# Scales of the first two weight slices spread over the partitions by TensorE instead of through DRAM

## The chip, the cores and the metric

The kernel runs on the 8 cores of one Trainium2 chip (two dies of four cores). Each core works alone on two of the sixteen sequences with its own copy of the weights; there is no traffic between cores. The metric is the device time of one launch in microseconds, which the slowest core sets.

Each core has five engines that run side by side and meet at semaphores: PE (TensorE, matmuls, PEld its weight loads), DVE (VectorE), ACT (ScalarE), POOL (GpSimd) and SP (SyncE, which here issues every DMA). Each engine works its own list of instructions strictly in order.

## The reference

One transformer block on `x` of 16 sequences x 256 tokens x 256 channels. A layer norm feeds an attention of 16 heads and, in parallel, a gated feed-forward net whose weights are stored as 4-bit codes with one scale per 32 weights:

```python
xn = _layernorm(x)
# attention: causal softmax, rope on q and k (x * [sin, cos])
qkv = xn @ qkv_w.T + qkv_b;  q, k = _rope(q), _rope(k)
att = softmax(where(causal, q @ k.T / 4, -inf)) @ v;  a = att @ out_w.T + out_b
# feed-forward, 256 -> 2048 -> 256
def dequant(codes, scales):           # two codes per byte, table of 16 values
    return (LUT[idx].reshape(N, K // 32, 32) * scales[:, :, None]).reshape(N, K)
Wg, Wu, Wd = dequant(gate...), dequant(up...), dequant(down...)
f = (gelu(xn @ Wg.T) * (xn @ Wu.T)) @ Wd.T
return x + a + f
```

## The kernel before

**Precision.** Each fp32 operand is split into a high and a low fp16 half, and a product is three matmuls (high x high, high x low, low x high). `three` (L760, matmul at L764) does this for two halves of 128 input channels, so six matmuls a product. Its line stands for the projections of q, k, v (weights in `w_space`) and for gate and up (weights in `W`).

**Feed-forward.** The 6144 columns of gate, up and down weights are cut into 12 slices of 512. For slice s, DVE takes the codes apart (`code_bits` L570, two instructions, and `code_values` L580) and multiplies them with the high and the low half of the scales (`high_of_weights` L585, `low_of_weights` L591) into `W`. The gate and up weights of hidden tile n lie in slice n // 2. PE then does `gate(n)`, `up(n)` for 16 tiles; ACT does the gelu (L441); DVE multiplies gelu and up (`hidden`, L644); ACT and POOL split the product into halves (L446, L378).

**Scales before.** A scale is needed on 16 partitions alike, for its 32 weights are 16 partitions of two codes. The scales come in as 96 rows (8 groups of 16 partitions x 12 slices) of 512. ACT and POOL split them (L478 to L481, L364), two DMAs write them to a DRAM workspace (L302), and for each slice a DMA reads the row of a group back to its partitions (`load_scales`, L260). The tile `scale` has four slots.

**Attention.** q and k are projected (`project_qk`), DVE adds the bias and multiplies the rope (`rope`, L600), ACT and POOL or DVE split them (`qk_high`, `qk_low`; POOL L368 and L373, DVE L607 `low_of_first_q`), two DMAs store them to DRAM (`store_stack`, L265) and twelve load them back for each sequence (`load_stack`, L275), rearranged by head. `scores(u)` (L835, masked at L843) runs behind the gate of tile n = u + 3, and DVE takes the row maxima (`row_max`, L625), two for each u. `scores(u)` waits for all but the last maximum of the step before. After the 16 tiles come the shifted scores, exponentials, values and the down projection.

**The start.** SP issues the loads in a written order: x of the first sequence, x of the second, the scales, the weights of q and k together, the fp16 identity, codes, biases, the weights of v. PE keeps itself busy with 13 matmuls on zeros (L965), transposes x (L782), projects q and k of the first sequence, v of the first, q and k of the second, v of the second, and goes over to `gate(0)`, which waits for slice 0 of `W` in both halves.

**What sets the order.** There is no scheduler: each engine's list is written out by hand. DVE makes the first slices between the ropes; the list from the first rope to the first `hidden` stands in L692 to L728. SP's list stands in L290 to L345.

Of the kernel before, what the change touches and what calls it, by code (L numbers as in the profile page):

```python
# [7 lines left out]
F32 = mybir.dt.float32  # L8
# [9 lines left out]
P = 128  # L18
# [35 lines left out]
SCALE_SLOTS = 4  # L54
INTER_RING = 6
WARM = 13
# [8 lines left out]
def build(nc, x, qkv_wT, qkv_b, v_b, out_wT, out_b, codes, scales, emb, masks, id_f32, id_f16, out):  # L65
    ctx = ExitStack()
    with ctx:
# [3 lines left out]
        def sem(name):  # L71
# [27 lines left out]
        mask_sb = sb("mask_sb", [P, T + P], F32)  # L99
        mask_q_sb, mask_k_sb = mask_sb[:, P:T], mask_sb[:, T:]  # L100
# [5 lines left out]
        idh = sb("idh", [P, P], F16)  # L106

# [45 lines left out]
        idh_in, idf_in, bias_in, const_in, wqk_loaded, wv_loaded, wo_loaded, scales_in, ob_in = (  # L153
            sem("idh_in"), sem("idf_in"), sem("bias_in"), sem("const_in"), sem("wqk_loaded"), sem("wv_loaded"),
# [14 lines left out]
        scale_split = sem("scale_split")  # L169
# [26 lines left out]
        block = ctx.enter_context(nc.Block())  # L196

# [45 lines left out]
        def _(sp):  # L243
# [52 lines left out]
            sp.dma_start(qb[:, :], qkv_b).then_inc(bias_in, 16)  # L296
            sp.dma_start(emb_sb[:, :], emb).then_inc(bias_in, 16)
# [8 lines left out]
            sp.dma_start(mask_sb[:, :], masks).then_inc(const_in, 16)  # L306
# [11 lines left out]
            load_scales(3)  # L318
# [30 lines left out]
        def _(pool):  # L349
# [40 lines left out]
            rstd_of_x(0)  # L390
            split_scales()
            low_of_x(1)
            rstd_of_x(1)
            low_of_x(2)
# [26 lines left out]
        def _(act):  # L421
# [60 lines left out]
            act.wait_ge(wqk_loaded, 16)  # L482
            high_of_wqkv(0, wqk_high)
            high_of_wqkv(1, wqk_high)
            for group in range(2):
                for part in range(2):
                    keep_xT(group, part)
            act.wait_ge(wv_loaded, 16)
            high_of_wqkv(2, wv_high)
            keep_xT(2, 0)  # L490
            keep_xT(2, 1)
            high_of_qk(0)
            high_of_qk(1)
# [605 lines left out]
```

## Time and profile before

| | us |
|---|---|
| median of 2 runs (122.36 to 124.47) | 123.42 |
| profiled execution | 123.36 |
| its span, slowest core (core 7) | 121.6 |
| spans of the 8 cores | 118.4 to 121.6 |
| around the span (123.36 - 121.6) | 1.76 |

| engine, slowest core | busy us | share |
|---|---|---|
| PE | 107.3 | 88% |
| DVE | 91.3 | 75% |
| ACT | 49.0 | 40% |
| POOL | 40.0 | 33% |

The span runs from the first to the last instruction of a core. Busy PE is not PE at its peak: matmuls are pipelined, and in some stretches the granted clock is half. The page was taken on core 7; the views of the trace can be asked of each core, and all times in them count from the start of that core's span.

### The profile page before, as it was taken

Reading aid. Unit: us, or ns where it says so; the run is one execution under the profiler, and the core shown is the slowest. Engines: PE = TensorE matmul, PEld = TensorE weight load, DVE = VectorE, ACT = ScalarE, POOL = GpSimd, SP = SyncE. Lnnn points to the kernel's source line nnn. Section 1 sums busy time; section 2 is a strip of 40 time slices with the busy share of each in tenths; the row PEclk is TensorE's granted clock in tenths of the full one; section 3 lists DMA queues with packets and bytes.
Section 4 is the critical chain, followed back from the end, with each engine's and each line's share of the span. In section 5 each row is a group of like instructions: output and inputs, shape, how many; then the busy total and the mean of one; then the engine's idle time right before and its main releaser. Section 6 shows DMA issues by size and latency. Waiting matters only on the chain.

```text
span 121.6 us, 2257 instructions; the slowest of 8 cores (118.4 to 121.6 us)
## 1 busy us (share of the span) xinstructions
PE 107.3 (88%) x850; PEld 61.3 (50%) x850; DVE 91.3 (75%) x185; ACT 49.0 (40%) x87; POOL 40.0 (33%) x37
## 2 busy tenths in 40 slices
PE   6909996079999699999999969997999999999991
PEld 2307885023444344444444424454655566989980
DVE  5646994899972999999999999999889952203042
ACT  4068253001333434233243514397747881431210
POOL 7744504600343054544434917525000000302200
PEclk9995999756999999999999999999999999999999
DMA  3996766843337925599603693000000000000022
GB/s 91 174 300 221 177 105 147 268 154 105 88 53 218 336 66 138 117 204 238 159 11 94 91 257 88 0 3 5 5 0 5 0 0 0 0 5 0 0 83 95
DMA packets 10707, 12.47 MB, mean 103 GB/s; under 512 B 1384, under 2 KB 6440, under 8 KB 10696
## 3 DMA queue, kind: packets, MB, share of 16 engines
q1 hardware_dynamic: 10696, 12.33, 40.3%
q8 instruction: 7, 0.11, 0.4%
q14 instruction: 4, 0.03, 0.2%
HBM read 10.32 MB, written 1.97 MB: 101 GB/s over the span
## 4 chain that ended last, share of the span: by engine, by line
PE 55%; DMA 17%; DVE 13%; SPq 6%; issue 3%; ACT 2%; POOL 1%; DVEq 0%
PE bank L764 23%; PE bank L945 16%; DMA scale<-ws_scales 6%; DMA stack<-qk_space 6%; DMA w_space<-in_qkv_wT 5%; SPq L275 5%; PE bank L894 4%; DVE bits L570 4%; PE bank L843 3%; PE bank L835 3%; PE bank L874 3%; DVE W L591 2%; PE bank L915 2%; DVE mx L625 2%; PE bank L899 1%
## 5 line engine op out<-in xcount | busy, mean ns | idle before, releaser
L764 PE MATMUL bank<-xT,W 128*128 128x512 f16 x192 | 45.8, 392 | 4.7 <-issue 4.7
L378 POOL TENSOR_TENSOR W<-inter,W 128x512 f16<-128x512 f32 x16 | 21.4, 1335 | 36.2 <-ACT W L446 36.2
L764 PEld LDWEIGHTS bank<-xT,W 128*128 128x128 f16 x192 | 19.1, 100 | 27.3 <-issue 8.0
L945 PE MATMUL bank<-W 128*128 128x256 f16 x192 | 24.7, 273 | 0.0
L441 ACT ACTIVATE gel<-bank 128x512 f32<-128x512 f32 x16 | 9.6, 598 | 36.3 <-PE bank L764 36.3
L945 PEld LDWEIGHTS bank<-W 128*128 128x128 f16 x192 | 17.6, 98 | 4.2 <-issue 1.9
L625 DVE TENSOR_REDUCE mx<-bank 128x2 f32<-128x512 f32 (+1 forms) x24 | 15.4, 681 | 0.0
L458 ACT ACTIVATE qk_space<-bank 128x512 f32<-128x512 f32 x24 | 13.1, 596 | 4.5 <-DVE bank L652 4.5
L585 DVE TENSOR_TENSOR W<-val,scale 128x1024 f16<-128x1024 f16 x12 | 9.5, 788 | 4.9 <-DMA scale<-ws_scales 4.8
L652 DVE TENSOR_TENSOR bank<-bank,mask_sb 128x256 f32<-128x256 f32 (+1 forms) x24 | 11.0, 512 | 1.8 <-PE bank L874 1.7
L570 DVE TENSOR_SCALAR bits<-code 128x512 int32<-128x512 int32 x24 | 12.1, 548 | 0.0
L382 POOL TENSOR_TENSOR w_space<-w_space 128x256 f16<-128x256 f32 x4 | 2.7, 670 | 27.1 <-ACT w_space L467 27.1
L446 ACT ACTIVATE W<-inter 128x512 f16<-128x512 f32 x16 | 10.0, 625 | 3.6 <-DVE inter L644 3.5
L644 DVE SCALAR_TENSOR_TENSOR inter<-bank,gel 128x512 f32<-128x512 f32 x16 | 10.9, 683 | 0.4 <-PE bank L764 0.3
L591 DVE TENSOR_TENSOR W<-val,scale 128x1024 f16<-128x1024 f16 x12 | 9.2, 764 | 0.0
L658 DVE RECIPROCAL rden<-bank 128x16 f32<-128x16 f32 x4 | 1.0, 258 | 10.2 <-PE bank L915 10.2
L580 DVE TENSOR_SCALAR val<-bits 128x1024 int16<-128x1024 int16 x12 | 8.3, 691 | 0.3
L965 PE MATMUL bank<-warm 128*128 128x512 f16 x14 | 5.7, 577 | 1.2 <-DVE warm L669 1.2
L764 PE MATMUL bank<-xT,w_space 128*128 128x128 f16 (+1 forms) x72 | 6.5, 256 | 0.2 <-ACT xT L430 0.2
L835 PE MATMUL bank<-ks,qs 48*128 48x128 f16 (+1 forms) x64 | 4.7, 246 | 1.9 <-DVE mx L625 1.9
L764 PEld LDWEIGHTS bank<-xT,w_space 128*128 128x128 f16 x72 | 5.8, 108 | 0.7 <-DVE w_space L561 0.4
L843 PE MATMUL bank<-tri,idb 128*128 128x256 bf16 (+1 forms) x24 | 5.6, 313 | 0.0
(69 smaller groups left out, 100.0 us busy)
## 6 DMA issues: line engine op xcount, KB each, us to landing
code<-in_codes SPq DMA_DIRECT2D x12, 256.0 KB, 7.0
scale<-ws_scales SPq DMA_DIRECT2D x12, 256.0 KB, 7.1
stack<-qk_space SPq DMA_DIRECT2D x4, 256.0 KB, 7.3
ks<-stack SPq DMA_DIRECT2D x12, 64.0 KB, 2.5
qs<-stack SPq DMA_DIRECT2D x12, 64.0 KB, 2.6
xs<-in_x SPq DMA_DIRECT2D x2, 256.0 KB, 3.1
w_space<-in_qkv_wT SPq DMA_DIRECT2D x1, 512.0 KB, 6.6
out<-res SPq DMA_DIRECT2D x4, 128.0 KB, 1.7
```

Source lines behind the costliest of these rows:

```text
L378: nc.gpsimd.tensor_tensor(inter16(n, 1), inter32(n), inter16(n, 0), ALU.subtract).then_inc(inter_low, 1)
L441: nc.scalar.activation(gel[:, n % 2, :], bG[n % 2][:, :], ACT.Gelu_apprx_tanh, scale=1.0 / WSF)\
L446: nc.scalar.activation(inter16(n, 0), inter32(n), ACT.Copy).then_inc(inter_high, 1)
L458: nc.scalar.activation(pT[:, n % PROBS, f, :], shifted_bank(m)[:, :], ACT.Exp, scale=D ** -0.5)\
L570: last = nc.vector.tensor_scalar(bits[:, nibble, :], code[:, s % CODE_SLOTS, :], up, 3, ALU.logical_shift_left, ALU.arith_shift_right)
L585: nc.vector.tensor_tensor(W[:, :, 0, slice_cols(s)], val[:, s % 2, :, :].bitcast(F16), scale[:, s % SCALE_SLOTS, 0, :].unsqueeze(1).broadc ...
L591: nc.vector.tensor_tensor(W[:, :, 1, slice_cols(s)], val[:, s % 2, :, :].bitcast(F16), scale[:, s % SCALE_SLOTS, 1, :].unsqueeze(1).broadc ...
L625: nc.vector.tensor_reduce(mx[:, b, qt, h:h + heads], s[:, :].rearrange("p (h k) -> p h k", h=heads), mybir.AxisListType.X, ALU.max).then_i ...
L644: nc.vector.scalar_tensor_tensor(out=inter[:, n % INTER_RING, :], in0=bU[n % 2][:, :], scalar=1.0 / WSF, in1=gel[:, n % 2, :], op0=ALU.mul ...
L652: nc.vector.tensor_tensor(s, s, mask_k_sb[:, :].unsqueeze(1).broadcast_to([P, heads, P]), ALU.add)\
L764: last = mm(dst, lhs(a, pl), rhs(a, pr), start=start and n == 0, stop=stop and n == len(terms) - 1, skip_group_check=True)
L945: last = mm(out_sums(s4, tail), inter16(n, pl)[:, s4 // 2, (s4 % 2) * P:(s4 % 2 + 1) * P], W[:, par, pr, cols], start=n == 0 and s4 % 2 == ...
```

## The change

Slices 0 and 1 no longer fetch their scales from DRAM. POOL builds, for each of the two, a selection matrix `pick` of 96 x 128 from the identity; PE multiplies it with the split scales `sc16` (96 x 512, high and low half apart: four matmuls in all) into PSUM banks, so that each of the 128 partitions gets the row of its group; ACT copies the four banks to `scale` (`keep_scale`). Slices 2 to 11 come through DRAM as before.

Around it the lists are written in a new order. SP loads the scales and the identity ahead of the second sequence's x, and the weights of q and of k by a DMA each; the scales of slice 3 are loaded ahead of the stores and loads of the q and k stack and no longer behind them. PE does 17 matmuls on zeros instead of 13, projects q and k of both sequences ahead of v of both. DVE makes slice 0 ahead of the second sequence's ropes. The bias scaling goes from DVE to POOL, two small casts (`tri`, `idb`) from DVE to ACT.

```diff
-WARM = 13
+WARM = 17
+        def scale_there(s):
+            if s < SPREAD:
+                return scale_kept, 2 * (s + 1)
+            return scale_in[s % SCALE_SLOTS], (s // SCALE_SLOTS + (s % SCALE_SLOTS >= SPREAD)) * 16
+        def spread_banks(s):
+            return (bProj[2:4], bV)[s]
@@ block.sync @@
             load_x(0)
+            sp.dma_start(sc[:, :], scales.rearrange("a (s n) -> (a s) n", n=SW)).then_inc(scales_in, 16)
+            sp.dma_start(idh[:, :], id_f16).then_inc(idh_in, 16)
             load_x(1)
-            sp.dma_start(sc[:, :], scales.rearrange("a (s n) -> (a s) n", n=SW)).then_inc(scales_in, 16)
-            sp.dma_start(wqkv_in[:, :, 0:2 * C], qkv_wT[:, :, 0:2 * C]).then_inc(wqk_loaded, 16)
-            sp.dma_start(idh[:, :], id_f16).then_inc(idh_in, 16)
+            for third in range(2):
+                cols = slice(third * C, (third + 1) * C)
+                sp.dma_start(wqkv_in[:, :, cols], qkv_wT[:, :, cols]).then_inc(wqk_loaded[third], 16)
...
-            load_scales(0)
-            load_scales(1)
             load_scales(2)
             load_codes(3)
+            load_scales(3)
             sp.wait_ge(qk_high, 1)
             store_stack(0, 0)
...
             load_stack(0, 1)
-            load_scales(3)
@@ block.gpsimd @@
             rstd_of_x(0)
+            pool.wait_ge(idh_in, 16)
+            for s in range(SPREAD):
+                rows = P // 16 * SLICES
+                nc.gpsimd.tensor_copy(pick[0:rows, s, :].rearrange("p (a k) -> p a k", k=16),
+                                      idh[0:rows, s:rows:SLICES].unsqueeze(2).broadcast_to([rows, P // 16, 16]))
             split_scales()
...
+            nc.gpsimd.tensor_scalar(qbs[:, :], qb[:, :], WSA, None, ALU.mult).then_inc(qb_scaled, 1)
@@ block.scalar @@
+            def keep_scale(s):
+                act.wait_ge(scale_spread, s + 1)
+                for part in range(2):
+                    nc.scalar.activation(scale[:, s, part, :], spread_banks(s)[part][:, :], ACT.Copy).then_inc(scale_kept, 1)
@@ block.vector @@
-            dve.wait_ge(idh_in, 16)
-            nc.vector.tensor_copy(tri[:, :], mask_q_sb).then_inc(tri_ready, 1)
-            nc.vector.tensor_copy(idb[:, :], idh[:, :]).then_inc(tri_ready, 1)
@@ block.tensor @@
+            def spread_scale(s):
+                if s == 0:
+                    pe.wait_ge(scale_split, 4)
+                rows = P // 16 * SLICES
+                pe.wait_ge(pick_ready, s + 1)
+                for part in range(2):
+                    last = mm(spread_banks(s)[part][:, :], pick[0:rows, s, :], sc16[:, part, :], start=True, stop=True)
+                last.then_inc(scale_spread, 1)
+            spread_scale(0)
             for pair in range(2):
...
+                if pair == 0:
+                    spread_scale(1)
             transpose_x(2, 1)
-            pe.wait_ge(wv_low, 1)
-            project_v(0)
-            project_v(1).then_inc(v_ready, 1)
             pe.wait_ge(xT_kept, 6)
+            pe.wait_ge(scale_kept, 2)
             for pair in range(2):
                 project_qk(2 * pair, slice(T, 2 * T), True)
                 project_qk(2 * pair + 1, slice(T, 2 * T), False).then_inc(proj_ready, 1)
-            project_v(2)
-            project_v(3).then_inc(v_ready, 1)
+            pe.wait_ge(wv_low, 1)
+            pe.wait_ge(scale_kept, 4)
+            for b in range(NB):
+                project_v(2 * b)
+                project_v(2 * b + 1).then_inc(v_ready, 1)
```

How the rows stand on **DVE**, from the first rope (L600, `qk_space` from a PSUM bank) to the first two slices of `W`. Before:

```order
L600 SCALAR_TENSOR_TENSOR qk_space<-bank,qbs,emb_sb 128x256 x2
L570 TENSOR_SCALAR bits<-code 128x512 x2
L600 SCALAR_TENSOR_TENSOR qk_space<-bank,qbs,emb_sb 128x256 x2
L580 TENSOR_SCALAR val<-bits 128x1024
L600 SCALAR_TENSOR_TENSOR qk_space<-bank,qbs,emb_sb 128x256 x4
L585 TENSOR_TENSOR W<-val,scale 128x2x512
L607 TENSOR_TENSOR qk_space<-qk_space 128x512
L591 TENSOR_TENSOR W<-val,scale 128x2x512
```

and with the change (L615 is `code_values`, L635 the rope, L596 the low half of the weights of v, L620 and L626 the two halves of `W`, L642 `low_of_first_q`):

```order
L615 TENSOR_SCALAR val<-bits 128x1024
L635 SCALAR_TENSOR_TENSOR qk_space<-bank,qbs,emb_sb 128x256 x2
L596 SCALAR_TENSOR_TENSOR w_space<-w_space 128x2x256
L635 SCALAR_TENSOR_TENSOR qk_space<-bank,qbs,emb_sb 128x256 x2
L620 TENSOR_TENSOR W<-val,scale 128x2x512
L626 TENSOR_TENSOR W<-val,scale 128x2x512
L642 TENSOR_TENSOR qk_space<-qk_space 128x512
L635 SCALAR_TENSOR_TENSOR qk_space<-bank,qbs,emb_sb 128x256 x4
```

Slice 0 of `W` moved ahead of the last four rope instructions and ahead of `low_of_first_q`; the codes of slice 0 are taken apart ahead of the first rope.

On **SP**, from the write of the scales to DRAM to the first loads of the stack. Before:

```order
L302 DMA ws_scales<-sc 8x12x1024 x2
L251 DMA code<-in_codes 128x512
L305 DMA vb<-in_v_b 128x256
L306 DMA mask_sb<-in_masks 128x384
L260 DMA scale<-ws_scales 128x1x1024 x3
L251 DMA code<-in_codes 128x512
L265 DMA stack<-qk_space 128x1024 x2
L275 DMA ks<-stack 16x8x256
```

and with the change:

```order
L318 DMA ws_scales<-sc 8x12x1024 x2
L265 DMA code<-in_codes 128x512
L321 DMA vb<-in_v_b 128x256
L322 DMA mask_sb<-in_masks 128x256
L274 DMA scale<-ws_scales 128x1x1024
L265 DMA code<-in_codes 128x512
L274 DMA scale<-ws_scales 128x1x1024
L279 DMA stack<-qk_space 128x1024 x2
```

Two loads of scales (slices 2 and 3) instead of three (0, 1 and 2) stand ahead of the stores of the stack; the load of slice 3 stood behind all twelve loads of the stack.

On **PE**, from the last transposes of x (L782, then L823) to the first scores (L835, then L876). Before:

```order
L782 MATMUL bank<-idh,x_space 128x128 x4
L764 MATMUL bank<-w_space,xT 128x256 x12
L764 MATMUL bank<-xT,w_space 128x256 x24
L764 MATMUL bank<-w_space,xT 128x256 x12
L764 MATMUL bank<-xT,W 128x512 x42
L835 MATMUL bank<-ks,qs 128x128 x8
```

and with the change:

```order
L823 MATMUL bank<-idh,x_space 128x128 x4
L795 MATMUL bank<-xT,w_space 128x256 x24
L795 MATMUL bank<-w_space,xT 128x256 x24
L795 MATMUL bank<-xT,W 128x512 x42
L876 MATMUL bank<-ks,qs 128x128 x8
```

The projections of v (`bank<-w_space,xT`) of both sequences now follow those of q and k; the 42 matmuls of gates and ups up to the first scores are the same.

## Rows read from the trace of the kernel before

**Rows 1.** First line of the page, core 7.

```profile
span 121.6 us, 2257 instructions; the slowest of 8 cores (118.4 to 121.6 us)
```

**Rows 2.** Chain of waits in order of time, core 7: start us, us, what.

```profile
31.86 6.91 DMA scale<-ws_scales
```

**Rows 3.** Timeline, core 7: start, length, engine, instruction, [idle before <- releaser].

```profile
15.16 1.85 SPq L260 DMA_DIRECT2D scale<-ws_scales  x3
...
21.83 1.94 DVE L585 TENSOR_TENSOR W<-val,scale 128x1024 f16<-128x1024 f16 x1 [1.89 <-DMA scale<-ws_scales]
...
25.07 11.33 PE L764 MATMUL bank<-xT,W 128*128 128x512 f16 x42 [4.74 <-issue]
...
38.80 0.69 DVE L585 TENSOR_TENSOR W<-val,scale 128x1024 f16<-128x1024 f16 x1 [2.89 <-DMA scale<-ws_scales]
...
40.84 0.39 PE L835 MATMUL bank<-ks,qs 48*128 48x256 f16 x4 [0.97 <-DVE mx L625]
```

**Rows 4.** Windows, core 7: stretch, us, PE busy (count), granted clock, DMA share, GB/s.

```profile
28.00:29.00 1.00, 1.00 (x4) 0.50 0.53 132
...
30.00:31.00 1.00, 1.00 (x6) 1.00 0.11 22
```

**Rows 5.** Timeline of core 0, the fastest core, same stage.

```profile
21.76 2.62 POOL L373 TENSOR_TENSOR qk_space<-qk_space 128x1024 f16<-128x1024 f32 x1 [1.78 <-ACT qk_space L435]
22.31 2.69 DVE L570 TENSOR_SCALAR bits<-code 128x512 int32<-128x512 int32 x2
22.50 6.64 PE L764 MATMUL bank<-xT,W 128*128 128x512 f16 x30 [1.51 <-issue]
...
26.44 0.69 DVE L591 TENSOR_TENSOR W<-val,scale 128x1024 f16<-128x1024 f16 x1
...
30.74 2.76 PE L764 MATMUL bank<-xT,W 128*128 128x512 f16 x12 [1.61 <-DVE inter L644]
...
33.56 1.53 DVE L580 TENSOR_SCALAR val<-bits 128x1024 int16<-128x1024 int16 x1
...
37.63 0.39 PE L835 MATMUL bank<-ks,qs 48*128 48x256 f16 x4 [0.67 <-DVE mx L625]
```

**Rows 6.** Spans of the cores and mean granted clock.

```profile
core 0: 118.4 us, clock 0.986
```

**Rows 7.** Groups by line and shape, core 7, 0 to 45 us: busy, mean ns.

```profile
L570 DVE TENSOR_SCALAR bits<-code 128x512 int32<-128x512 int32 x10 | 4.0, 441 | 0.0
L441 ACT ACTIVATE gel<-bank 128x512 f32<-128x512 f32 x6 | 3.6, 598 | 16.6 <-PE bank L764 16.6
L600 DVE SCALAR_TENSOR_TENSOR qk_space<-bank,qbs,emb_sb 128x256 f32<-128x256 f32 x8 | 3.5, 479 | 0.6 <-PE bank L764 0.4
L580 DVE TENSOR_SCALAR val<-bits 128x1024 int16<-128x1024 int16 x5 | 3.5, 692 | 0.1
L692 DVE TENSOR_SCALAR qbs<-qb 128x4 f32<-128x4 f32 x1 | 0.6, 631 | 0.0
```

**Rows 8.** DMA issues of the page: KB each, median us to landing.

```profile
xs<-in_x SPq DMA_DIRECT2D x2, 256.0 KB, 3.1
...
sc<-in_scales SPq DMA_DIRECT2D x1, 192.0 KB, 4.7
...
idh<-in_id_f SPq DMA_DIRECT2D x1, 32.0 KB, 6.0
```

**Rows 9.** Timeline, core 7, 0 to 15 us.

```profile
1.74 0.46 SPq L292 DMA_DIRECT2D sc<-in_scales  x1
...
10.64 1.07 POOL L352 TENSOR_TENSOR rstd<-vareps,minus_half 128x2 f32<-128x2 f32 x1 [1.15 <-DVE vareps L538]
...
11.74 1.74 DVE L543 TENSOR_SCALAR x_space<-xs,moments,rstd 128x256 f16<-128x256 f32 x4 [0.59 <-POOL rstd L352]
```

**Rows 10.** First load of the stack on core 7; first scores on core 1.

```profile
24.84 0.35 SPq L275 DMA_DIRECT2D ks<-stack  x1
...
35.81 0.40 PE L835 MATMUL bank<-ks,qs 48*128 48x128 f16 x8 [2.64 <-DMA ks<-stack]
```

More of the change, by code:

```diff
@@ L54 @@
 SCALE_SLOTS = 4
+SPREAD = 2
 INTER_RING = 6
-WARM = 13
+WARM = 17
 WARM_MORE = 1
@@ L98, in build @@
         emb_sb = sb("emb_sb", [P, T], F32)
-        mask_sb = sb("mask_sb", [P, T + P], F32)
-        mask_q_sb, mask_k_sb = mask_sb[:, P:T], mask_sb[:, T:]
+        mask_sb = sb("mask_sb", [P, 2 * P], F32)
+        mask_q_sb, mask_k_sb = mask_sb[:, 0:P], mask_sb[:, P:]
         tri = sb("tri", [P, P], BF16)
@@ L106, in build @@
         idh = sb("idh", [P, P], F16)
+        pick = sb("pick", [P, SPREAD, P], F16)
         qk_space = sb("qk_space", [P, PROBS * FILLS * 512], F32)
@@ L168, in build @@
             sem("qb_scaled"))
-        scale_split = sem("scale_split")
+        pick_ready = sem("pick_ready")
+        scale_split, scale_spread, scale_kept = sem("scale_split"), sem("scale_spread"), sem("scale_kept")
         stats_done, moments_ready, eps_added, rstd_ready, x_high, xT_ready, xT_kept = (
@@ L390, in _ @@
             rstd_of_x(0)
+            pool.wait_ge(idh_in, 16)
+            for s in range(SPREAD):
+                rows = P // 16 * SLICES
+                nc.gpsimd.tensor_copy(pick[0:rows, s, :].rearrange("p (a k) -> p a k", k=16),
+                                      idh[0:rows, s:rows:SLICES].unsqueeze(2).broadcast_to([rows, P // 16, 16]))\
+                    .then_inc(pick_ready, 1)
             split_scales()
@@ L393, in _ @@
             rstd_of_x(1)
+            pool.wait_ge(qb_in, 16)
+            nc.gpsimd.tensor_scalar(qbs[:, :], qb[:, :], WSA, None, ALU.mult).then_inc(qb_scaled, 1)
             low_of_x(2)
@@ L481, in _ @@
             nc.scalar.activation(sc16[:, 0, :], sc_high[:, :], ACT.Copy).then_inc(scale_split, 1)
-            act.wait_ge(wqk_loaded, 16)
+            act.wait_ge(wqk_loaded[0], 16)
             high_of_wqkv(0, wqk_high)
+            keep_xT(0, 0)
+            keep_xT(0, 1)
+            act.wait_ge(wqk_loaded[1], 16)
             high_of_wqkv(1, wqk_high)
-            for group in range(2):
-                for part in range(2):
-                    keep_xT(group, part)
+            keep_xT(1, 0)
+            keep_xT(1, 1)
+            keep_scale(0)
             act.wait_ge(wv_loaded, 16)
             high_of_wqkv(2, wv_high)
+            keep_scale(1)
             keep_xT(2, 0)
@@ L492, in _ @@
             high_of_qk(0)
+            act.wait_ge(const_in, 2 * 16)
+            nc.scalar.activation(tri[:, :], mask_q_sb, ACT.Copy).then_inc(tri_ready, 1)
+            nc.scalar.activation(idb[:, :], idh[:, :], ACT.Copy).then_inc(tri_ready, 1)
             high_of_qk(1)
@@ L683, in _ @@
             all_of_x(1)
+            moments_of_x(1)
             low_of_wqkv(0, wqk_high, 1, wqk_low)
-            moments_of_x(1)
             low_of_wqkv(1, wqk_high, 2, wqk_low)
@@ L689, in _ @@
                 all_of_x(tt)
-            low_of_wqkv(2, wv_high, 1, wv_low)
-            dve.wait_ge(bias_in, 2 * 16)
-            nc.vector.tensor_scalar(qbs[:, :], qb[:, :], WSA, None, ALU.mult).then_inc(qb_scaled, 1)
+            code_bits(0)
+            code_values(0)
+            dve.wait_ge(emb_in, 16)
             dve.wait_ge(qb_scaled, 1)
             rope(0, 0)
-            code_bits(0)
+            low_of_wqkv(2, wv_high, 1, wv_low)
             rope(0, 1)
-            code_values(0)
+            high_of_weights(0)
+            low_of_weights(0)
+            low_of_first_q()
             rope(1, 0)
             rope(1, 1)
-            high_of_weights(0)
-            low_of_first_q()
-            low_of_weights(0)
             code_bits(1)
```

13 lines of the change are left out of this document (7 added, 6 removed).

## The prediction, made before the changed kernel had run

> **What bounds the kernel now.** I read the page's first line for the slowest core [rows 1], then its chain of waits in order of time, then the timeline of that core between 15 and 41 us, the clock in the same stretch, and the same stage on the fastest core. The reader is to see one thing in each. In the chain, one piece of 6.9 us between 31.9 and 38.8 is a load of scales and nothing else [rows 2]. In the timeline, DVE waits twice for scales out of DRAM: 1.89 us ahead of slice 0, whose load was issued at 15.16, and 2.89 us ahead of slice 3 [rows 3]. Behind the first of them PE stands idle for 4.74 us, from 20.3 to 25.07, since `gate(0)` needs slice 0 [rows 3]. After this idle stretch the granted clock is 0.50, the level of 1.2 GHz, and it is back at 2.4 GHz only by 30 us [rows 4]: the 42 matmuls of 512 columns take 11.33 us [rows 3], where core 0 takes 6.64 for 30, so 9.3 for 42 [rows 5], a loss of 2.0 us. On core 0 the scales come earlier, PE idles 1.51 us and keeps its clock, and there DVE alone sets the pace: PE waits 1.61 us for DVE's `inter` at 30.74 and 0.67 us for its maxima at 37.63 [rows 5].
>
> The mark for the whole start is the first matmul of `scores(1)`: 40.84 on core 7 [rows 3], 37.63 on core 0 [rows 5]. From there to the end it is 121.6 - 40.84 = 80.76 on core 7 [rows 1, 3] and 118.4 - 37.63 = 80.77 on core 0 [rows 5, 6]. The rest of the kernel is rigid: what the start gains, the span gains. So the question is when `scores(1)` begins on the slowest core.
>
> **The change, part by part.**
>
> *Removed.* The two waits for scales, PE's 4.74 us of idle time and the 2.0 us at half clock. They overlap, and they only count down to what is late next, which is DVE's list. DVE also loses the bias scaling, 0.63 us [rows 7].
>
> *SP's new order.* The second sequence's x now stands behind the scales and the identity. Before, the scales were third in the queue and landed 4.7 us after 1.74, at 6.4 [rows 8, 9]. The same bytes and the 32 KB of the identity now stand ahead of the end of x, so I take 6.6. Issued at about 2.2, it cannot land ahead of 5.3, by its own 3.1 us, and lands at 8.2 by the identity's 6.0 us [rows 8]; both ends are kept. It matters, because DVE takes the statistics of the second sequence ahead of the passes over the first: seven passes of about 0.4 (four take 1.74 [rows 9]) bring it to 9.5, POOL's low half and its power of 1.07 us [rows 9] to 10.9, the four passes of 1.74 to 12.7. Before, they ended at 11.74 + 1.74 = 13.5 [rows 9]. The gain here is 0.8 us, where the landing leaves it.
>
> *DVE's list from 12.7.* Codes of slice 0 apart, 2 x 0.44 and 0.69, less overlap 1.4 [rows 7]: 14.1. First ropes 0.9 [rows 7]: 15.0. Low half of v's weights, about the 0.69 of a `W` half [rows 5]: 15.7. Second ropes: 16.6. Slice 0 of `W`, two halves of 0.69 less overlap, 1.3: 17.9, against 25.0 before, where `gate(0)` began right behind it [rows 3]. DVE no longer waits for scales there, for PE's four spreading matmuls and ACT's four copies lie earlier: a copy of a 128x512 bank costs about the gelu's 0.60 [rows 7], 2.4 us in all, the first pair around 11 to 12 us.
>
> `low_of_first_q` comes next, while POOL splits the first k. No row shows these two side by side. If DVE is not held, 0.6 us; if it is, it waits 1.1 us more, about half of POOL's 2.62 for twice the columns [rows 5]. The nearest rows are DVE's instructions during that POOL instruction: two of 0.44 took 2.69, ending when POOL had ended [rows 5], and a `W` half took 1.94 instead of 0.69 [rows 3]. I take held: 19.6. The GPSIMD Engine Reference of the Trainium skill (1. Specifications) says that POOL shares its SBUF interfaces with DVE, with contention where DVE runs in a 2-port mode or has two SBUF inputs; by it `low_of_first_q`, with two SBUF inputs, is held, which speaks against putting it there, and by a free DVE the sum below would be 1.1 us lower.
>
> Four ropes 1.8: 21.4. Codes of slice 1, 1.4: 22.8. Now POOL splits the second q and k, 2.1 to 2.6 us [rows 5], from about 22.6, behind ACT's split; slice 1 of `W` is held until 25.0 and done at 26.3. On core 0 it was done at 26.44 + 0.69 = 27.1, and `scores(1)` began 10.5 us later, in a stretch that DVE filled [rows 5]. The list behind slice 1 is the same but for two small casts that go to ACT, so `scores(1)` would begin at 26.3 + 10.5 = **36.8**. Where POOL holds neither this slice nor `low_of_first_q`, it is 34.0 by DVE.
>
> *PE's list.* Four spreading matmuls, at 0.22 us each [rows 5] or twice that at half clock, 0.9 to 1.8 us, stand between projections that wait for DVE. The projections ended at 25.07 - 4.74 = 20.3 [rows 3]; I put them at 21.2 (20.3 and 22.1 as ends). `gate(0)` follows at once; 42 matmuls of 0.22 end at 30.5 if nothing holds them. What is late next is `hidden(0)`: it stands behind slice 1, v and the codes of slice 2, as on core 0, so `up(2)` waits about 1.5 us. If ACT's copies make x of the second sequence late for PE, its ropes are late: they are needed at 19.6 and PE has the first of them at about 17, so 2 us are covered.
>
> *POOL's two copies to `pick`.* Not shown before; between nothing and the 1.07 of its power over 2 columns [rows 9], I take 0.4 each. They lie ahead of the split of the scales. Even 2.1 us put the split's end near 9, and PE's first spreading stands behind transposes that wait for 9.5. Cost nothing.
>
> *The stack.* Its first load was issued at 24.84 [rows 10]. One load of scales fewer stands in front of the stores, 1 to 1.5 us, so 23.5. The loads took until 35.81 on core 1, where PE waited 2.64 for the last of them [rows 10], 11 us or less. So `scores(0)` can begin by 31.5 to 34.5, and `scores(1)`, a masking and 12 matmuls later, 3.3 us, by 34.8 to 37.8. On most cores this lies under DVE's 36.8; on the worst it tops it.
>
> *Sum.* 36.8 and 0.4 for the slowest of eight (a choice; the 3.2 us between the cores' spans [rows 1] came mostly from the late scales and the clock) is 37.2. 37.2 + 80.8 = 118.0 us of span, and 1.76 around it (123.36 - 121.6): **119.7 us**, 3.6 less than the profiled execution. That execution lies at the median shown, 123.42. The forecast's own range is 118.6 to 120.9.
>
> **The rivals.**
>
> *DVE is freer than I take it* (0.17). POOL holds nothing, or x lands near 5.3. For: no row shows `low_of_first_q` held. Against: the two rows above. Then the stack and PE bound `scores(1)` near 35.0: 35.0 + 80.8 + 1.8 = 117.6.
>
> *The start is late all the same* (0.22). Either x lands towards 8.2, 1.6 us later, or PE is at half clock through the projections: 24 matmuls of 128 columns and the spreading then end about 1.2 us after the second ropes want them. For: PE does little between its zeros and the first projections, and lost its clock after an idle stretch before [rows 4]. Against: it idled 1.51 us on core 0 without loss [rows 5]. `scores(1)` at 38.4: 121.0; with both, 39.9 and 122.5.
>
> *The scales were not what holds PE* (0.05). If the copies wait so long in ACT's queue that slice 0 is ready no earlier than on core 0, the slowest core ends like core 0 or like core 7: 120.2 to 123.4. Against: nothing in ACT's queue ahead of them comes later than the weights of k, at about 9.
>
> *Slower* (0.04). PE stays at 1.2 GHz from `gate(0)` on. From 21.2, 54 matmuls of 0.22 and a masking of 0.7 reach `scores(1)` at 33.8; each at half clock adds 0.22. From the 32nd on it passes 40.84, and with all 54 it is 45.7, so 128 us. Against: on core 7 the clock was back after some five microseconds of dense matmuls [rows 3, 4]. TensorE: Matmul & The Clock Gate of the Trainium skill (Part 1) calls the throttled state the default one, which activity releases; by it dense gates come back to full clock, which the rows bear out.
>
> **How the numbers follow.** 2%, about what a measurement of this kernel tells from no change, is 2.5 us: faster means under 120.9. The forecast (0.52) gives nearly all its chance to faster, 0.50, the freer DVE 0.17, the late start 0.03 of its 0.22: 0.70. Within 2%: 0.02, 0.19 and 0.05, so 0.26. Slower: 0.04. The range goes from 117.3, the stack's bound on a good execution, to 121.6, inside the late start.
>
> **What would show it.** In the profile of the changed kernel: no wait of DVE for scales in slices 0, 1 and 3; `gate(0)` near 21 with under 1.5 us of PE idle ahead of it and full clock; slice 0 of `W` done near 18, slice 1 near 26; a DVE instruction of more than 1.5 us while POOL splits q and k; PE waiting for `inter` ahead of `up(2)`; the slowest `scores(1)` near 37; 80.8 us from there to the end. I am wrong if that last stretch changes, if PE waits for the stack on most cores, or if x of the second sequence lands well away from 6.6.

## The result, and the profile after

| | us |
|---|---|
| before, median of all 10 runs (seven of them 122.36 to 124.47) | 124.08 |
| the change, median of 11 runs (118.89 to 120.19) | 119.17 |
| ratio, 95% interval | 0.9674 (0.9625 to 0.9723) |
| profiled execution of the change | 118.97 |
| its span, slowest core (core 6); all cores | 116.9; 115.9 to 116.9 |

Executions in which a die or a core ran disturbed (up to 137 us for the kernel before) are left out of the ratios, but not out of the medians of all runs. By the ratio the change is 3.3% faster, about 4 us. The forecast was 119.7, 0.5 above the median.

The first line of the page and the chain of waits by engine, core 6. In the chain, DMA has 5% of the span; before, one load of scales alone had 6.9 us of it [rows 2].

```profile
span 116.9 us, 2281 instructions; the slowest of 8 cores (115.9 to 116.9 us)
PE 58%; DVE 25%; issue 8%; DMA 5%; SPq 1%; ACT 1%; DVEq 0%
```

The chain in order of time (start, length, what), core 6. Its one long DMA piece is the load of x; from there DVE carries most of it until PE has the tiles to itself. No load of scales is left in it.

```profile
2.20 5.68 DMA xs<-in_x
7.91 0.75 DVE stats L564 x2
...
12.24 1.73 DVE x_space L578 x4
...
25.26 0.68 DVE W L626
```

The timeline of core 6 (start, length, engine, line, instruction, count, and in brackets the idle time before it and what ended it). These rows answer [rows 3]: L564 takes the statistics of the second sequence's x, L806 is the spreading, L474 ACT's copy of it, L620 and L626 the halves of `W`, L642 `low_of_first_q`, L382 and L387 POOL's splits of k and of the second q and k, L876 the scores.

```profile
7.91 0.75 DVE L564 BATCH_NORM_STATS2 stats<-xs 128x6 f32<-128x256 f32 x2 [2.06 <-DMA xs<-in_x]
11.27 1.06 PE L806 MATMUL bank<-sc,pick 96*128 96x512 f16 x2
12.23 1.74 DVE L578 TENSOR_SCALAR x_space<-xs,moments,rstd 128x256 f16<-128x256 f32 x4
12.37 1.09 ACT L474 ACTIVATE scale<-bank 128x512 f16<-128x512 f32 x2 [0.47 <-PE bank L806]
18.53 0.68 DVE L626 TENSOR_TENSOR W<-val,scale 128x1024 f16<-128x1024 f16 x1
19.14 0.69 DVE L642 TENSOR_TENSOR qk_space<-qk_space 128x512 f16<-128x512 f32 x1
19.18 1.66 POOL L382 TENSOR_TENSOR qk_space<-qk_space 128x512 f16<-128x512 f32 x1 [4.35 <-ACT qk_space L457]
22.56 9.53 PE L795 MATMUL bank<-xT,W 128*128 128x512 f16 x42
22.57 2.21 POOL L387 TENSOR_TENSOR qk_space<-qk_space 128x1024 f16<-128x1024 f32 x1 [1.72 <-ACT qk_space L457]
22.91 2.43 DVE L620 TENSOR_TENSOR W<-val,scale 128x1024 f16<-128x1024 f16 x1
25.26 0.68 DVE L626 TENSOR_TENSOR W<-val,scale 128x1024 f16<-128x1024 f16 x1
36.21 0.40 PE L876 MATMUL bank<-ks,qs 48*128 48x256 f16 x4 [0.67 <-DVE mx L660]
```

Slice 0 of `W` is done at 18.53 + 0.68 = 19.21, where the kernel before still waited; the 42 matmuls of the gates begin at 22.56 without an idle stretch ahead of them and take 9.53 us, not the 11.33 of [rows 3]. `scores(1)` begins at 36.21, against 40.84.

Clock in windows of core 6 (stretch, us, busy time and count of PE, PEld, DVE, ACT, POOL, granted clock, DMA share, GB/s), which answer [rows 4], and the spans.

```profile
11.00:12.00 1.00, 0.92 (x4) 0.49 (x5) 1.00 (x3) 0.89 (x3) 0.90 (x2) 0.50 0.88 251
...
14.00:15.00 1.00, 1.00 (x16) 0.76 (x13) 1.00 (x2) 0.13 (x1) 0.78 (x1) 1.00 0.61 80
```

```profile
core 0: 115.9 us, clock 1.000
...
core 6: 116.9 us, clock 0.985
```

Core 6 is the only one of this execution with a stretch at half clock, and it lies before the gates. Core 0 had none. Its rows, against [rows 5]:

```profile
6.21 0.75 DVE L564 BATCH_NORM_STATS2 stats<-xs 128x6 f32<-128x256 f32 x2 [0.91 <-DMA xs<-in_x]
...
11.17 1.74 DVE L578 TENSOR_SCALAR x_space<-xs,moments,rstd 128x256 f16<-128x256 f32 x4
...
20.31 6.64 PE L795 MATMUL bank<-xT,W 128*128 128x512 f16 x30
...
28.26 2.76 PE L795 MATMUL bank<-xT,W 128*128 128x512 f16 x12 [1.31 <-DVE inter L679]
...
35.15 0.39 PE L876 MATMUL bank<-ks,qs 48*128 48x256 f16 x4 [0.50 <-DVE mx L660]
```

On all eight cores it is 80.69 to 80.78 us from `scores(1)` to the end, as before the change [rows 1, 3, 5, 6]. And on the cores where x lands at 6.9 or later, `scores(1)` follows 28.3 us behind it: 28.30 on core 6 (36.21 - 7.91), 28.30 to 28.34 on four others. On the three where x lands sooner it follows 28.45 to 28.94 behind, for there DVE's first passes over x run into POOL's split of the scales: on core 0 three of them took 1.68 us instead of the 1.04 of core 6. **The start of the changed kernel is one unbroken list of DVE, with POOL's holds in it, that begins when the second sequence's x has landed.** Half clock on core 6 cost nothing behind that.

### The profile page after: what moved, and what is told of

Its sections match the earlier page's. It is cut to its first block, busy times and chain, and to the rows that moved or that the text cites. A ratio compares the mean times of both kernels' runs of the same rounds, so it can differ in the third digit from the quotient of the medians.

```text
span 116.9 us, 2281 instructions; the slowest of 8 cores (115.9 to 116.9 us)
## 1 busy us (share of the span) xinstructions
PE 107.8 (92%) x858; PEld 61.5 (53%) x858; DVE 92.2 (79%) x182; ACT 51.9 (44%) x93; POOL 41.8 (36%) x40
## 4 chain that ended last, share of the span: by engine, by line
PE 58%; DVE 25%; issue 8%; DMA 5%; SPq 1%; ACT 1%; DVEq 0%
PE bank L795 24%; PE bank L986 17%; DVE bits L605 6%; DMA xs<-in_x 5%; PE bank L935 4%; DVE W L626 4%; PE bank L884 3%; PE bank L876 3%; PE bank L915 3%; DVE x_space L578 3%; DVE qk_space L635 2%; DVE W L620 2%; PE bank L956 2%; DVE w_space L596 2%; DVE mx L660 2%
## 5 line engine op out<-in xcount | busy, mean ns | idle before, releaser
L795 PE MATMUL bank<-xT,W 128*128 128x512 f16 x192 | 43.9, 379 | 0.1
L392 POOL TENSOR_TENSOR W<-inter,W 128x512 f16<-128x512 f32 x16 | 22.2, 1386 | 29.2 <-ACT W L468 29.2
L795 PEld LDWEIGHTS bank<-xT,W 128*128 128x128 f16 x192 | 18.6, 98 | 21.1 <-DVE inter L679 0.6
L605 DVE TENSOR_SCALAR bits<-code 128x512 int32<-128x512 int32 x24 | 12.7, 572 | 0.0
L620 DVE TENSOR_TENSOR W<-val,scale 128x1024 f16<-128x1024 f16 x12 | 9.9, 827 | 0.1
L615 DVE TENSOR_SCALAR val<-bits 128x1024 int16<-128x1024 int16 x12 | 9.1, 762 | 0.3
L626 DVE TENSOR_TENSOR W<-val,scale 128x1024 f16<-128x1024 f16 x12 | 9.2, 764 | 0.0
L1006 PE MATMUL bank<-warm 128*128 128x512 f16 x18 | 7.2, 578 | 1.2 <-DVE warm L704 1.2
L876 PE MATMUL bank<-ks,qs 48*128 48x128 f16 (+1 forms) x64 | 4.7, 246 | 1.6 <-DVE mx L660 1.6
```

Of the source, the lines that this page charges most:

```text
L392: nc.gpsimd.tensor_tensor(inter16(n, 1), inter32(n), inter16(n, 0), ALU.subtract).then_inc(inter_low, 1)
L605: last = nc.vector.tensor_scalar(bits[:, nibble, :], code[:, s % CODE_SLOTS, :], up, 3, ALU.logical_shift_left, ALU.arith_shift_right)
L620: nc.vector.tensor_tensor(W[:, :, 0, slice_cols(s)], val[:, s % 2, :, :].bitcast(F16), scale[:, s % SCALE_SLOTS, 0, :].unsqueeze(1).broadc ...
L626: nc.vector.tensor_tensor(W[:, :, 1, slice_cols(s)], val[:, s % 2, :, :].bitcast(F16), scale[:, s % SCALE_SLOTS, 1, :].unsqueeze(1).broadc ...
L795: last = mm(dst, lhs(a, pl), rhs(a, pr), start=start and n == 0, stop=stop and n == len(terms) - 1, skip_group_check=True)
```

## The experiments

Three groups of runs, each on one chip, with the kernel before timed beside them. Ratios are to the kernel before of the same group.

**The change again**, in the first and in the third group, as the measure for its neighbours.

> The changed kernel once more, as the anchor for the three beside it. Theory T1 (the gain is the time of scores(1), which DVE's list sets once scales 0, 1 and 3 no longer come late): scores(1) at 35 to 36.5 on every core, 80.7 us from there to the end, 118.9 to 119.7 us. Rival R1 (the gain is mostly the clock, which stayed at full speed): the same time, but a core that falls to half clock again would end over 1 us later than the others.

Measured: 119.66 us, 0.9666 (0.960 to 0.9732). Half clock at the projections on cores 3, 5 and 6, `scores(1)` at 36.3 to 37.3 there and 34.7 to 36.2 elsewhere. The three ended last, as the rival says, core 5 1.2 us behind the last of the others; but x also landed last on them, at 7.92 to 8.41, and from there to `scores(1)` it is 28.30 and 28.36 on two of them, as on cores at full clock, and 29.08 on core 5. So most of their lateness is x, and the clock at most 0.8 us.

> The change as it is, on the chip of this group, so that the edits below have it beside them. T (the scales' DRAM way was what held the start): 118.9 to 120.2 us, 0.960 to 0.973 of the kernel before; the slowest scores(1) at 36 to 37.3, 80.7 us from there to the end.

Measured: 118.88 us, 0.9604 (0.9562 to 0.9646); `scores(1)` at 35.2 to 36.1. The two differ by 0.8 us in the median.

**The spreading undone, the new order kept.**

```diff
-SPREAD = 2
+SPREAD = 0
+            load_scales(0)
+            load_scales(1)
             load_scales(2)
...
-            spread_scale(0)
-            keep_scale(0)
```

> The change with slices 0 and 1 fetched through DRAM again (no selection matrices, no spreading matmuls, no copies by ScalarE), all lists else in the new order; four loads of scales now stand ahead of the stack. T1: DVE reaches slice 0 near 18, the scales land at 20 to 22, so the list behind it moves by 2.5 to 4 us: scores(1) at 38 to 40, time 121.5 to 123.5. R2 (the new order gives the gain, the spreading is idle): 119 to 120, no wait for scales in the rows.

Measured: 123.89 us, 0.9987 (0.9948 to 1.0026): the whole gain is gone. Even the shortest of its ten executions, 121.70, is longer than each of the change in this group (120.19 at most). Core 2 of its profile, whose clock was 0.998 (the execution, of 124.92 us, is the longest of its ten):

```profile
22.14 0.69 DVE L619 TENSOR_TENSOR W<-val,scale 128x1024 f16<-128x1024 f16 x1 [5.29 <-DMA scale<-ws_scales]
...
23.53 5.34 PE L794 MATMUL bank<-xT,W 128*128 128x512 f16 x24 [3.27 <-DVE W L619]
...
40.41 0.40 PE L875 MATMUL bank<-ks,qs 48*128 48x256 f16 x4 [0.67 <-DVE mx L659]
```

DVE waits 5.29 us for slice 0, where it waited 1.89 on core 7 of the kernel before [rows 3]: the scales arrive at about the same time (slice 0's first half begins at 22.14 here and began at 21.83 there), but the new list reaches slice 0 sooner and has the second ropes behind it. The wait differs from core to core: 1.75 to 6.02 us on seven of them, most on the slowest, core 3 (span 123.1), and none on core 1. For the time of the slowest core the new order is worth nothing without the spreading; the clock is not needed to explain the loss, since core 2 kept it. I had expected 121.5 to 123.5, so I had given the order some gain of its own.

This kernel also shows what `low_of_first_q` costs when POOL comes first. On core 1 it (L641 here) began 0.18 us behind POOL's split of k:

```profile
19.20 1.27 POOL L383 TENSOR_TENSOR qk_space<-qk_space 128x512 f16<-128x512 f32 x1 [4.35 <-ACT qk_space L458]
19.38 1.65 DVE L641 TENSOR_TENSOR qk_space<-qk_space 128x512 f16<-128x512 f32 x1
```

It took 1.65 us. In the change it begins 0.04 us ahead of that split and takes 0.69, as shown above.

**Slice 3's load behind the stack again.**

```diff
             load_codes(3)
-            load_scales(3)
...
             load_stack(0, 1)
+            load_scales(3)
```

> The change with the load of slice 3's scales put back behind the twelve loads of the stack. T1: it lands 6 to 7 us after an issue near 29, at 35 to 36, and slice 3 of W, which DVE reaches at 34.2, waits 1 to 2 us; scores(1) at 37 to 38, time 120.2 to 121.2. R3 (the stack is next and gains 0.5 to 1 us from one load fewer ahead of it): scores(0) earlier, time within 0.5 us of the change.

Measured: 122.22 us, 0.9875 (0.9801 to 0.9949), against 0.9666 for the change in the same group: 2.1%, some 2.6 us, more than expected. On core 2, at a clock of 0.999:

```profile
34.70 0.69 DVE L620 TENSOR_TENSOR W<-val,scale 128x1024 f16<-128x1024 f16 x1 [0.68 <-DMA scale<-ws_scales]
```

```profile
37.69 0.39 PE L876 MATMUL bank<-ks,qs 48*128 48x256 f16 x4 [2.40 <-DVE mx L660]
```

On cores 4 and 5 the clock fell to half around this wait (37.3 to 40.7 on core 4), and from `scores(1)` to the end it was 82.2 and 82.4 us instead of 80.7. On core 2 the wait itself is short. But it puts the second half of the slice behind the start of POOL's split at 34.75, and that half took 1.64 us instead of 0.68:

```profile
35.30 1.64 DVE L626 TENSOR_TENSOR W<-val,scale 128x1024 f16<-128x1024 f16 x1
```

So the move of one load is worth a wait, a hold that follows from it and, on some cores, the clock behind both. Without the spreading all of the 3.3% is lost, without this move 2.1%: the two do not add up, which fits waits that stand one behind the other on one list; no run undoes both.

**The order of PE undone**: v of the first sequence ahead of q and k of the second.

```diff
+            project_v(0)
+            project_v(1).then_inc(v_ready, 1)
             for pair in range(2):
                 project_qk(2 * pair, slice(T, 2 * T), True)
...
-            for b in range(NB):
-                project_v(2 * b)
...
```

> One part of the new order undone: TensorE projects v of the first sequence ahead of q and k of the second again, as the kernel before did. T (TensorE's order doesn't matter, since VectorE has slice 0 and the low half of the first q to do meanwhile): the 24 matmuls of v, 128x256 each, take 1.4 to 2.8 us and put the second sequence's ropes back by at most 1.0 us; the slowest scores(1) 0 to 1.0 us later than in the change of this group, 119.2 to 120.7 us. Rival (the order is a part of the gain of its own): VectorE waits over 1.5 us for the second ropes, and the time is 121 us or more.

Measured: 120.07 us, 0.9705 (0.9647 to 0.9762), by the ratios 1.0% or 1.2 us over the change's 0.9604 in the same group. Core 3, where v waits for DVE's low half of its weights, and DVE then for PE:

```profile
16.14 1.49 PE L795 MATMUL bank<-w_space,xT 128*128 128x256 f16 x12 [1.85 <-DVE w_space L596]
```

```profile
18.98 0.88 DVE L635 SCALAR_TENSOR_TENSOR qk_space<-bank,qbs,emb_sb 128x256 f32<-128x256 f32 x2 [0.28 <-PE bank L795]
20.29 0.88 DVE L635 SCALAR_TENSOR_TENSOR qk_space<-bank,qbs,emb_sb 128x256 f32<-128x256 f32 x2 [0.43 <-PE bank L795]
```

0.71 us of waits on DVE's list, inside the at most 1.0 that was allowed, so the order does matter a little, and not the 1.5 of the rival. From the landing of x to `scores(1)` it is 29.2 us on seven cores, 0.9 more than in the change. PE's order is a small part of the gain. (My text counted 24 matmuls; 12 stand there.)

**v's copies ahead of slice 1.** DVE does the two `keep_v`, which read PSUM, while POOL splits the second q and k, and slice 1 behind them.

```diff
+            keep_v(0)
+            keep_v(1)
             high_of_weights(1)
             low_of_weights(1)
-            keep_v(0)
-            keep_v(1)
```

> The change with one swap in DVE's list: both keep_v stand ahead of slice 1 of W instead of behind it, so that DVE works out of PSUM while GpSimd splits the second sequence's q and k. T1 with DVE held by GpSimd's instruction (the W multiply took 2.43 us instead of 0.68): the hold of 1.7 us is filled by the 1.4 us of keep_v, scores(1) at 34.8 to 35.0, time 117.8 to 118.3, where the stack's landing near 31.5 bounds it next. R4 (the long multiply is not a hold by GpSimd, or keep_v is held as well): no change, 119 to 119.5.

Measured: 120.55 us, 0.9677 (0.9513 to 0.984), no gain that can be told. On core 0:

```profile
21.68 1.41 DVE L649 SCALAR_TENSOR_TENSOR V<-bank,vb 128x256 f32<-128x256 f32 x4
23.01 1.29 DVE L620 TENSOR_TENSOR W<-val,scale 128x1024 f16<-128x1024 f16 x1
```

The first half of slice 1 took 1.29 us instead of 2.43, `scores(1)` began at 33.85 there, 27.0 us behind x instead of 28.3, and the span was 114.6. The hold is what the prediction took it for. Cores 2 and 6 gained as much (27.0). The others gained less than 1 us or nothing: 1 and 5 waited 1.66 and 1.53 us for the stack, 3, 4 and 7 had half clock at the projections, and on core 3 x landed as late as 9.16. And the slowest, core 4 (span 118.4), lost 2.5 us in the tail, where it is 83.26 us from `scores(1)` to the end:

```profile
67.05 0.39 PE L876 MATMUL bank<-ks,qs 48*128 48x256 f16 x4 [1.81 <-DVE mx L660]
...
67.60 4.44 PE L795 MATMUL bank<-xT,W 128*128 128x512 f16 x12
```

PE waits there for maxima behind two code instructions that run beside POOL's add (L433, see below). The wait is 0.97 us on core 0 of the change; here it is 1.81, the granted clock behind it is 0.50, and 12 matmuls take 4.44 us instead of 2.75. So the time of this kernel hides what its list gained.

**The second x ahead of the scales.**

```diff
+            load_x(1)
             sp.dma_start(sc[:, :], ...)
             sp.dma_start(idh[:, :], id_f16)
-            load_x(1)
```

> The change with the second sequence's x loaded ahead of the scales and the identity again. T1 (x behind the scales landed at 6.2 to 7.9 and DVE waits 2 us for it, the first wait in the chain): it lands near 4.8, DVE's first passes begin 1 to 2 us earlier; the weights of q and k, landing at 8.6 to 9.3, then bound the projections: scores(1) 0.6 to 1.3 us earlier, about 34.3 on a core at full clock, time 118 to 118.8. R7 (the weights or the stack bound it anyway): 119.2 to 119.7. A third case: the scales and the identity come too late for the transposes and the spreading, 119.7 to 121.

Measured: 0.9562 (0.9498 to 0.9625), from two of four runs, 118.77 and 118.47 us (the others took 121.61 and 132.40), with spans of 115.5 to 116.6 in the profiled one. On core 0:

```profile
4.91 0.75 DVE L564 BATCH_NORM_STATS2 stats<-xs 128x6 f32<-128x256 f32 x2
...
8.90 0.71 DVE L596 SCALAR_TENSOR_TENSOR w_space<-w_space 128x512 f16<-128x512 f32 x1 [0.92 <-ACT w_space L446]
...
11.27 1.74 DVE L578 TENSOR_SCALAR x_space<-xs,moments,rstd 128x256 f16<-128x256 f32 x4 [0.59 <-POOL rstd L366]
```

The statistics began 1.3 us earlier than on core 0 of the change (6.21), and the four passes no earlier (11.27 against 11.17): DVE waits for the weights of q instead, and `scores(1)` began at 35.24, no earlier than the 35.15 of the change. So the time came out as expected without the earlier `scores(1)` that was to give it. What this order can save is the lateness of the cores on which x would land at 7 or 8; the change did not run in this group, so that it saves this is not shown.

**Clock at the projections, taken away and secured.** 13 matmuls on zeros as before the change, and in the other kernel 20, with two groups of 2 among the transposes.

```diff
-WARM = 17
+WARM = 13
```

> The change with 13 matmuls on zeros ahead of the first transposes, as before. T2: PE stands idle about 1.5 us longer ahead of the transposes, more cores fall to half clock in the projections (most of the eight), gate(0) near 23 to 24 on those, scores(1) 1 to 1.5 us later: time 119.8 to 120.8. R6 (DVE's list covers the projections, so their clock costs nothing): half clock on most cores and the same 119.2 to 119.7.

Measured: 119.42 us, 0.9635 (0.9578 to 0.9692). All eight cores were at half clock at the projections, and it cost little: from x to `scores(1)` it is 28.3 us on four cores and 0.2 to 0.7 more on the other four. The fastest:

```profile
core 2: 115.4 us, clock 0.985
```

```profile
21.40 9.23 PE L795 MATMUL bank<-xT,W 128*128 128x512 f16 x42
```

`gate(0)` is about 1 us later than on core 0 of the change, and the 42 matmuls run through without the wait of 1.31 us for `inter`: PE came later to a place where it would have waited.

```diff
-WARM = 17
+WARM = 20
             transpose_x(0, 0)
+            warm_up(2)
...
-            warm_up(WARM_MORE)
+            warm_up(2)
```

> The change with more matmuls on zeros in PE's gaps of the start: 20 instead of 17 ahead of the transposes, 2 behind the first transposes and 2 instead of 1 behind the next two. T2 (what sets the slowest core now is the half clock that some cores get between the zeros and the projections, so that gate(0) begins at 23 to 24 instead of 20 to 21): no core at half clock from 8 to 17 us, gate(0) at 20 to 21.3 on every core, slowest span 116.2 to 116.6, time 118.2 to 118.6. R5 (the spread between cores is x landing late, not the clock): the slowest core stays near 117.3, time 119.2 to 119.7.

Measured: 118.85 us, 0.9582 (0.9545 to 0.9619). No core at half clock, as expected, but against 0.9604 for the change in its better group no gain that can be told. Between all cores at half clock and none lies about half a per cent (119.42 and 118.85 us on one chip).

**POOL's adds of the output bias moved.** In the tail, `code_bits` ran beside one POOL instruction of 2.4 us (L433). It is moved behind POOL's last split of the hidden product.

```diff
-                if n == 11:
-                    nc.gpsimd.tensor_tensor(xs[:, :, :], xs[:, :, :], ob[...], ALU.add)
...
             low_of_inter(NTILES - 1)
+            nc.gpsimd.tensor_tensor(xs[:, :, :], xs[:, :, :], ob[...], ALU.add)
```

> The change with GpSimd's addition of the output bias to x (2.36 us) moved from the twelfth hidden tile to behind the last one. T3 (VectorE's 32-bit and 16-bit instructions with SBUF inputs are held while GpSimd works): the pair of code instructions that took 3.6 us beside it takes 0.75 to 1.9, PE's wait of 0.97 us for the maxima behind it goes, and the 80.7 us from scores(1) to the end become 79.6 to 80.0: time 118.2 to 118.8. R8 (the long pair has another cause): it stays at 3.6 us, no change.

Measured: 0.9535 (0.9454 to 0.9617), from three of four runs, 117.84 to 118.64 us (the fourth took 136.25). From `scores(1)` to the end it is 79.65 to 79.76 us on all cores, 1.0 less. First core 0 of the change, then of this kernel:

```profile
60.88 2.36 POOL L433 TENSOR_TENSOR xs<-xs,ob 128x1024 f32<-128x1024 f32 x1
63.20 1.34 POOL L392 TENSOR_TENSOR W<-inter,W 128x512 f16<-128x512 f32 x1
```

```profile
61.19 3.63 DVE L605 TENSOR_SCALAR bits<-code 128x512 int32<-128x512 int32 x2
```

```profile
61.23 0.75 DVE L603 TENSOR_SCALAR bits<-code 128x512 int32<-128x512 int32 x2
...
76.36 2.79 DVE L685 TENSOR_TENSOR bank<-bank,mask_sb 128x256 f32<-128x256 f32 x6
```

```profile
77.42 2.35 POOL L432 TENSOR_TENSOR xs<-xs,ob 128x1024 f32<-128x1024 f32 x1
```

Beside POOL's add, and the split that followed it at once (63.20 to 64.54), the two code instructions took 3.63 us and ended at 64.82; without the add they took 0.75, and were over before the next split. In its new place it runs beside six masking instructions that read a PSUM bank, and they take 2.79 us together, 0.47 each: none of them is held for the 2.35 of the add.

**Two edits together**: the fill and the moved adds.

> More matmuls on zeros ahead of the projections (20, and two groups of 2 among the transposes) and POOL's two adds of the output bias moved behind its last split of the hidden product. T (the two are independent, the first keeps the clock at the projections, the second takes 1.0 us off the tail): 117.2 to 118.2 us; no core at half clock ahead of gate(0), slowest scores(1) at 35.5 to 36.2, 79.7 us from there to the end. Rival (what the first gained was the chip, not the clock): the slowest scores(1) as in the change of this group, so only the 1.0 us of the tail.

Measured: 117.98 us (117.77 to 118.46), 0.9533 (0.9488 to 0.9577), on the same chip as the change's 118.88: 0.9 us less, the 1.0 of the tail, as the rival had it. So this run shows no gain of the fill. Its ratio and that of the moved adds alone (0.9535) are the lowest of this study. In the profiled execution every core has its clock, and the slowest is again the one with the latest x:

```profile
span 116.4 us, 2293 instructions; the slowest of 8 cores (114.9 to 116.4 us)
```

```profile
8.33 0.75 DVE L562 BATCH_NORM_STATS2 stats<-xs 128x6 f32<-128x256 f32 x2 [2.62 <-DMA xs<-in_x]
```

`scores(1)` began there at 36.73, 28.4 us behind 8.33.

**Four edits together**: the fill, x first, v's copies first and the moved adds.

> Four edits together: the fill of zeros, the second sequence's x ahead of the scales in SP's queue, the two keep_v ahead of slice 1 (so that VectorE has work of no shared kind while POOL splits the second q and k), and POOL's two adds behind its last split. T (each saves on VectorE's list or on the tail what it saved alone, and the fill keeps the clock): scores(1) at 33.9 to 35.0, 79.7 from there, 115.5 to 116.8 us. Rival (the loads of the stack become the bound ahead of scores(0)): scores(0) waits over 1 us for the stack on several cores, scores(1) no earlier than 35.3, 117.0 to 118.0 us, as with the two edits alone.

Measured: 119.18 us in the median of all six (118.03 to 120.95), 0.959 (0.9525 to 0.9655): by the ratio no better than two of the four (0.9533), and over both expectations. On core 0, then on core 3:

```profile
31.53 0.40 PE L874 MATMUL bank<-ks,qs 48*128 48x128 f16 x8 [2.04 <-DMA ks<-stack]
```

```profile
31.96 4.44 PE L793 MATMUL bank<-xT,W 128*128 128x512 f16 x12
```

PE waits for the stack ahead of `scores(0)` on seven cores, 0.97 to 2.04 us, and begins it at 31.1 to 32.5, where it began in the change: what DVE gained is waited away for the stack. `scores(1)` lies at 34.6 to 36.3. On core 3, behind a wait of 2.00, the clock was at half from 32.7 to 36.1 and the next 12 matmuls took 4.44 us instead of 2.75. Cores with one stretch at half clock ended at 114.4 to 116.0 in this execution, those without at 114.3 to 115.6; whether this is what spreads the times of the other runs is not shown, as they have no trace.

## Why the prediction held, and where its steps missed

**The frame held.** The tail was rigid to 0.1 us (80.8 forecast), slices 0, 1 and 3 had no wait for scales left, `gate(0)` began without idle time ahead of it and at full clock, slice 1 was held by POOL, and `up(2)` waited 1.30 to 1.31 us for `inter` on seven cores (about 1.5 forecast).

**The sum, by its terms.** On core 6:

| step | forecast | measured |
|---|---|---|
| second x lands | 6.6 | 7.91 (6.2 to 7.4 elsewhere) |
| its passes end | 12.7 | 13.97 |
| slice 0 done | 17.9 | 19.21 |
| `low_of_first_q` done | 19.6 | 19.83 |
| slice 1 done | 26.3 | 25.94 |
| `scores(1)`, from slice 1 | 10.5 | 10.27 |
| added for the slowest core | 0.4 | 0 |
| `scores(1)` on the slowest core | 37.2 | 36.21 |
| from there to the end | 80.8 | 80.69 |
| around the span | 1.76 | 118.97 - 116.9 = 2.07 |

The small prices stood as costed and hidden: two of ACT's copies 1.09 us (1.2 forecast), the spreading 1.06 and 0.60 us, POOL's two copies to `pick` 0.52 us for both (0.8). The projections ended at 22.56 on core 6 and at 20.31 to 20.88 elsewhere (21.2 forecast, 20.3 to 22.1).

Two terms were off by about a microsecond or more, in opposite directions. **x landed 1.3 us late**, inside its bounds of 5.3 to 8.2, but by the prediction's own words a landing well away from 6.6 was a sign of being wrong. And **`low_of_first_q` was not held**: it took 0.69 us, where I had put 1.7. I had two rows in which DVE ended with POOL, and took from them that DVE always is the one that waits. Here DVE began at 19.14 and POOL at 19.18, and POOL's L382 took 1.66 us, about half of L387's 2.21 plus what it was held: DVE's instruction ended at 19.83, POOL's at 20.84. DVE is ahead by 0.04 to 0.05 us on all eight cores, and where POOL came first, in the kernel without the spreading, the same instruction took 1.65. The trace of the kernel before had a row that could have told: on its core 0 a half of `W` began 0.05 us ahead of the POOL split of 2.62 us [rows 5] and was not held:

```profile
21.71 0.68 DVE L591 TENSOR_TENSOR W<-val,scale 128x1024 f16<-128x1024 f16 x1
```

The page SBUF — State Buffer of the Trainium skill (Who interferes with whom) says that the order of issue decides who blocks, and that the second waits until the first is done; by it this step costs DVE nothing, and the trace agrees here and in the held slice 1, where POOL began first (22.57 against 22.91). Slice 1 came out as costed: POOL's split ended at 22.57 + 2.21 = 24.78 (25.0 forecast), and the two halves were done 25.94 - 24.78 = 1.16 behind it (1.3).

**The 0.4 for the slowest of eight** was not a term of its own. The cores differ by when x lands, which was already in the sum: taken at its late end it gives the slowest core, at its middle the others, whose `scores(1)` lay at 35.15 to 35.72. The two misses above cancel on core 6 alone, so that the total came within 0.5 us is in part luck: with x at 6.6 and `low_of_first_q` held, as forecast, `scores(1)` would have lain at 36.8 before any allowance, and the two cores with x at 6.7 and 6.8 began it at 35.26 and 35.21.

**The rivals.** The late start came in part: x towards 8 and half clock at the projections, both on core 6, and yet no 121, for half clock then costs little (0 to 0.8 us up to `scores(1)`, by the repeated change and the kernel with 13 zeros). In the rival I had let it reach the second ropes; the profile and the kernel with 13 zeros show that DVE has work until they come (on core 5 of the repeated change, with half clock until 16.5, DVE waited 0.37 and 0.23 us for them). The freer DVE came in part too, without its time. That the scales were not what holds PE is refuted by the kernel without the spreading, in which they hold it again. No core stayed at half clock through the gates, the way on which it would have been slower.

**The stack** lay just under DVE's list, as forecast: `scores(0)` at 31.1 to 32.0 with waits of 0.23 to 0.47 us on three cores. It is the next limit, by the kernel with four edits.

**What stays open**: why x lands between 6.0 and 9.2 from core to core and run to run in the change's queue order. Ahead of the scales and the identity it landed at 4.7 to 6.0, so what stands ahead of it is a part of the answer; the spread is not explained. Not tried was the spreading with the old order of the lists, so what the spreading would be worth alone is not known.

## What to carry to other kernels

Find the instruction from which the critical engine's list runs without a gap, and time everything from there: here one landing plus 28.3 us gave `scores(1)` on every core where no other wait took over, and a half clock of PE inside that time cost 0 to 0.8 us. A faster source for one operand pays only if the list behind it meets no second late transfer: the spreading needed slice 3 moved, and on most cores what was taken off DVE after that went into waits for the stack. Before an engine's instruction is put beside POOL's, look which of the two begins first, and whether it reads PSUM.

## What the runs showed of the hardware

- DVE and POOL held each other for whole instructions: a `W` half 2.43 us instead of 0.68, two code instructions 3.63 instead of 0.75, and POOL's split 1.66 instead of 1.16 when DVE had begun 0.04 us earlier. Which of the two began first decided who waited: `low_of_first_q` took 0.69 us when it began 0.04 ahead of POOL and 1.65 when 0.18 behind. The code instructions have one input in SBUF. DVE's masking, which reads a bank, took 0.47 each beside a POOL add of 2.35 us.
- Scales read back from DRAM let slice 0 begin at 19.2 to 24.2 us on seven cores of one execution, behind DVE's waits of 1.75 to 6.02; in the old order DVE waited 0.54 to 2.20 on three cores and not on five. What a late landing costs depends on how early the list asks for it.
- Waits of PE of 1.8 to 2.7 us ahead of the scores were followed by a stretch at half clock on some cores and not on others, even in one and the same execution: on core 3 of the kernel with four edits behind 2.00, on core 0 not behind 2.04.
